# Order of the halving, of the transposed reads and of two small VectorE operations in an eight-image attention pipeline

**Trace summary.** The page is one execution under the profiler, slowest core; times in us unless marked ns, Lnnn a source line. Parts: engine busy times, 40 slices in busy tenths (PEclk is TensorE's granted clock), DMA queues, the critical chain, the costliest instruction groups (busy, mean ns, idle before and its releaser), DMA issues.

```text
span 258.4 us, 3993 instructions; the slowest of 8 cores (251.0 to 258.4 us)
## 1 busy us (share of the span) xinstructions
PE 246.5 (95%) x1281; PEld 204.7 (79%) x1281; DVE 223.6 (87%) x431; ACT 175.6 (68%) x316; POOL 171.9 (67%) x254
## 2 busy tenths in 40 slices
PE   7999999999799989999999999999699999999994
PEld 6978878877687867888888888788488788888894
DVE  2699996888899979999999998999679989888693
ACT  1258976756779746887679777873668768678550
POOL 4519553797799957999499958997299916410200
PEclk9999999999999999999999999999889999999999
DMA  5800499588939995799848995798949999692241
GB/s 146 258 3 4 162 140 289 91 237 186 159 106 211 280 225 97 244 254 254 166 109 278 207 244 90 266 154 208 234 136 256 221 262 172 205 231 54 62 164 41
DMA packets 80149, 45.88 MB, mean 178 GB/s; under 512 B 71808, under 2 KB 73600, under 8 KB 80128
## 3 DMA queue, kind: packets, MB, share of 16 engines
q1 hardware_dynamic: 78472, 41.69, 70.2%
q10 hardware_dynamic: 1656, 3.93, 6.1%
HBM read 6.82 MB, written 20.97 MB: 108 GB/s over the span
## 4 chain that ended last, share of the span: by engine, by line
PE 59%; DVE 14%; DMA 8%; issue 6%; POOL 5%; ACT 3%; SPq 3%; ACTq 1%; POOLq 0%; DVEq 0%
PE ps_out L969 7%; PE ps_out L971 7%; PE ps_out L970 7%; PE ps_scores L1055 6%; PE ps_scores L1056 6%; PE ps_scores L1058 6%; DMA probs<-planes 6%; DVE ps_scores L1372 5%; PE ps_trans L1091 4%; PE ps_scores L942 3%; PE ps_front L1016 3%; DVE probs_t_low L1411 3%; DMA planes<-halves 2%; POOL halves L664 2%; SPq L560 2%
## 5 line engine op out<-in xcount | busy, mean ns | idle before, releaser
L664 POOL COPY halves<-probs 128x512 uint16<-128x512 uint16 x136 | 90.1, 708 | 5.5 <-ACT probs L868 5.4
L868 ACT ACTIVATE probs<-ps_scores,neg_max 128x1024 f32<-128x1024 f32 x62 | 69.2, 1116 | 33.7 <-DVE neg_max L1372 33.4
L1372 DVE CUSTOM_DVE_ANT_0 ps_scores<-ps_scores,row_term 128x1024 f32<-128x1024 f32 x62 | 76.0, 1226 | 5.3 <-PE ps_scores L1058 4.2
L969 PE MATMUL ps_out<-probs_t_high,v_high 128*128 128x512 f32 (+1 forms) x118 | 51.2, 434 | 6.2 <-DVE scaled L1431 4.5
L1411 DVE TENSOR_TENSOR probs_t_low<-probs,probs_t_high 128x512 fp32r<-128x512 f32 (+1 forms) x54 | 51.8, 960 | 0.0
L1055 PE MATMUL ps_scores<-hn_s_high,g_high 128*128 128x512 f32 x122 | 50.3, 412 | 0.0
L1056 PE MATMUL ps_scores<-hn_s_low,g_high 128*128 128x512 f32 x122 | 48.0, 394 | 0.0
L971 PE MATMUL ps_out<-probs_t_high,v_low 128*128 128x512 f32 (+1 forms) x118 | 46.4, 393 | 0.0
L843 ACT ACTIVATE probs_t_high<-probs 128x512 fp32r<-128x512 f32 (+1 forms) x54 | 38.9, 721 | 10.9 <-DMA probs<-planes 10.1
L970 PE MATMUL ps_out<-probs_t_low,v_high 128*128 128x512 f32 (+1 forms) x118 | 45.9, 389 | 0.0
L685 POOL TENSOR_TENSOR image<-scaled,image 128x512 f32<-128x512 f32 x14 | 19.2, 1376 | 35.7 <-DVE scaled L1431 35.6
(11 more groups left out here) (178 smaller groups left out, 368.3 us busy)
## 6 DMA issues: line engine op xcount, KB each, us to landing
planes<-halves SPq DMA_DIRECT2D x34, 512.0 KB, 4.7
scale<-inverses ACTq DMA_DIRECT2D x6, 512.0 KB, 5.2
image<-in_x SPq DMA_DIRECT2D x3, 512.0 KB, 7.9
out<-image SPq DMA_DIRECT2D x3, 512.0 KB, 6.4
scale<-inverses SPq DMA_DIRECT2D x2, 512.0 KB, 4.7
inverses<-inv_rows ACTq DMA_DIRECT2D x6, 128.0 KB
probs<-planes SPq DMA_TRANSPOSE x34, 6.7
image<-in_x SPq DMA_DIRECT2D x2, 256.0 KB, 3.4
```

The lines of the kernel that those rows point to most:

```text
L664: pool.tensor_copy(halves[n % PLANES][:, :, keys], words[:, :, keys]).then_inc(halves_ready, 1)
L868: act.activation(probs[parity][:, tile, :], scores_banks(a, tile)[:, :], ACT.Exp, scale=-1.0, bias=neg_max[parity][:, tile:tile + 1], accu ...
L969: pe.matmul(ps, stationary[HIGH], moving[HIGH], start=start, stop=False)
L1372: dve.tensor_tensor_reduce(out=banks[:, :], in0=banks[:, :], in1=row_term[parity][:, tile:tile + 1].broadcast_to([P, N]), scale=-1.0, scal ...
```

**Starting point.**

| what | before |
|---|---|
| time, median of 3 runs | 271.7 us (257.56 to 272.11) |
| the profiled execution's own time | 260.08 us |
| its span on the slowest core (core 2) | 258.4 us |
| spans of the eight cores | 251.0 to 258.4 us |
| granted TensorE clock, core 2 / the others | 0.991 / 0.999 to 1.000 |
| PE (TensorE) busy | 246.5 us, 95% |
| DVE (VectorE) busy | 223.6 us, 87% |
| ACT (ScalarE) busy | 175.6 us, 68% |
| POOL (GpSimd) busy | 171.9 us, 67% |
| chain that ended last: PE / DVE / DMA / POOL | 59% / 14% / 8% / 5% |

**Task.**

```python
def block(x, ...):                       # twice: 32 groups, then 8 groups
    hn = group_norm(x, w, b)             # x: 32 images, 128 channels, 32x32 = 1024 tokens
    q, k, v = wq@hn + bq, wk@hn + bk, wv@hn + bv
    attn = softmax(q.T @ k * C**-0.5)    # 1024 x 1024 for each image
    return x + wo @ (v @ attn.T) + bo
x = block(x, L0...); x = block(x, L1...)
```

**Modification.** In SyncE's order, the transposed read of tile 2 is issued straight after that of tile 1, before the halves of tile 4 are written. In GpSimd's order of each step from 2 on, tile 0 is halved ahead of `output(1, a - 2)` and of the rstd, gain and shift. The addition `output(0, 0)` goes from step 2 into step 1. On VectorE, the reciprocals and inverse rows of block 1 come behind the maxima and the low parts of slot 0 of step 2 and no longer ahead of them.

```diff
@@ SyncE, order of a block b
                     write_halves(b, tile)
                     if i == 1 and b >= IMAGES + 2:
                         store(b - IMAGES - 2)
-                    if i:
+                    if i and tile != 4:
                         fetch_transposed(b, tiles[i - 1])
+                    if tile == 2:
+                        fetch_transposed(b, tile)
                 fetch_transposed(b, tiles[-1])
@@ GpSimd, order of a step a
                     biased(0)
+                    output(0, 0)
                     biased(1)
                     return
                 if after:
                     group_squares(a + 1, after.block)
                     group_variances(a + 1, after.block)
-                if a == 2:
-                    output(0, 0)
+                halve_if(0)
                 output(1, a - 2)
                 if after:
                     reciprocal_of_scattered(a + 1)
                     gain_and_shift(a + 1, after.block)
-                halve_if(0)
                 halve_if(1)
@@ VectorE, order of a step a
-                    if a > 1 and slot == 0:
+                    if a > 2 and slot == 0:
                         reciprocals(a - 1)
                         inverse_rows(a - 1)
...
                     if turn_in(a, slot):
                         low_probs(*turn_in(a, slot))
+                    if (a, slot) == (2, 0):
+                        reciprocals(1)
+                        inverse_rows(1)
```

**Forecast.** TensorE, busy for 95% of the span, was taken to set the time. Of its 4.18 us of waits 3.5 were counted as won: 271.7 - 3.5 = 268.2 us, predicted as 268 us, range 252.5 to 272.5 us.

**Effect.** Change in run time: +2.5%.

The changed kernel takes 265.61 us, the median of 6 runs (263.67 to 267.28 us); the kernel before took 271.72 us, the median of 6 (257.56 to 272.34 us). These medians can't be divided by each other: four of the six runs before lie at 271.7 to 272.3 us, with some of the cores at a lower granted TensorE clock, and two at 257.56 and 260.42 us; over the undisturbed runs alone the ratio of after to before is 1.0247, 95% interval 1.0162 to 1.0331. **The change made the kernel about 2.5% slower**; slower is clear, and whether by more than 2% the interval leaves open.

The account below looks back on a forecast made before the run.

Parts of the forecast that it names:

- the statement that in the steps without a wait for a read the change does nothing: Outside steps 3 and 6: nothing waits for the transposed reads there, so no gain or loss was expected.
- The gain of 3.5 us: Start of steps 3 and 6: 3.5 of TensorE's 4.18 us of waiting counted as won, the rest turning into another wait.
- The waits at the start of steps 3 and 6: ScalarE waited 3.31 and 4.25 us for a transposed read, VectorE's scaled output came late, and TensorE stood 1.62 and 2.56 us.
- The moved reciprocals: On VectorE: moving them was to free some 0.6 us at a place of little weight.
- The other side: GpSimd's tile 0 (2.7 us) ahead of gain and shift: normalisation 1.5 us late in each of six steps, about 281 us.
- The starting point of the sum: The time before the change, 271.7 us, from which the forecast subtracted its 3.5 us.

**Why the prediction was wrong.**

**The step that failed is the statement that in the steps without a wait for a read the change does nothing.** The prediction judged each engine's order by who waits for whom, and left out that two engines may hold each other up with no semaphore between them. The main cause of the 2.5% is that GpSimd, once it halves tile 0 before it adds the output and makes the gain and shift, runs its 1.29 us two-input operations at the very moment at which VectorE makes the low parts of the moved tiles (the subtractions, with both inputs in SBUF, that split the probabilities coming back from DRAM). Such a low part takes 0.67 us alone and 1.67 us when it starts just behind a GpSimd operation. The 54 of them went from 50.3 to 62.6 us in sum (medians of the cores), and a middle step from 28.2 to 30.5 us. With that one reordering undone and the rest kept, they took 50.5 us and the spans of the cores came back to 252.9 to 255.0 us; with that reordering alone in the kernel before, they took 61.7 us and the spans were 258.7 to 260.1 us. With the GpSimd operations cut into quarters, the low parts took 52.0 us in the unchanged new order, and a middle step 28.6 us.

The meetings repeat by themselves. GpSimd's pattern, a 1.29 us operation and the halving of a tile, comes every 3.94 us (140.52, 144.46, 148.40 us). Before, the low parts of slots 4, 5 and 6 of a middle step came 3.0 and 3.2 us apart (109.72, 112.74 and 115.95 us), so they slid past GpSimd's operations and met at most an end. Each meeting adds 1.0 us, which makes a slot 3.94 us long too, and the next low part meets the next operation. A shift of 1.5 us was enough to fall into this: GpSimd's first subtraction of a step began 1.4 us behind the low part of slot 4 before, and now begins 0.16 us ahead of it.

**The gain of 3.5 us was read from one core.** The waits at the start of steps 3 and 6, TensorE idle for 1.62 and 2.56 us, are those of core 2, the slowest, which stood 5.4 us above the median of the cores. On cores 1, 4 and 6 TensorE had no wait of 0.7 us or more from step 3 on. ScalarE waited for the reads on every core (4.1 to 10.1 us, median 6.8 us), and in steps where the prediction saw no wait too (1.20 and 1.07 us at the start of steps 5 and 7 of core 2), mostly without TensorE standing behind it. The general pace of 28.2 us a step is that of TensorE's own work: on core 2 it was busy for 28.20 of 28.20 us of a middle step.

**What healed the waits is mostly what made the loss.** ScalarE's waits for the reads fell to 0.6 us or less on every core. With the halving of tile 0 put back and the new read order kept, a median of 4.3 us remained (0.8 to 8.0 us); with that halving alone and the old read order, 0.5 us remained (0 to 3.1 us). The longer steps of 30.5 us aren't the reason: with GpSimd's operations cut into quarters the middle steps last 28.6 us, and from step 3 on no core waits as long as 0.1 us in all. So it was mostly the early halving that brought the reads in time, and the same early halving brought the meetings. With it put back the median span was 253.65 us, no better than the 253.0 us before.

**The moved reciprocals were held to be of little weight; they cost time in step 2.** They feed a transfer that ScalarE's own queue issues, and ScalarE can't go on to its next work before it has issued it. In the kernel before, the inverse rows were ready at 64.25 us and the issue ran beside an exponential of ScalarE:

```profile
65.46 1.12 ACTq L499 DMA_DIRECT2D inverses<-inv_rows  x1
```

ScalarE's next activation (`g_high`) began at 66.62 us there. The chain of waits of the changed kernel shows the new order (start, length, piece):

```profile
64.92 0.86 DVE probs_t_low L1412
65.94 0.46 DVE inv_rows L1389
66.41 1.11 ACTq L499
67.57 0.70 ACT g_high L827
```

The low part ahead of it comes 0.87 us earlier than before (64.84 against 65.71 us), and `g_high` still comes 0.95 us later. TensorE's timeline shows what it came to:

```profile
69.19 0.91 PE L1017 MATMUL ps_front<-ext_t,hn 128*128 128x130 f32 x6 [1.62 <-DVE g_low L1363]
```

The kernel with the halving put back has this wait too (1.63 us) and takes 30.7 us for step 2, against 28.9 us before; the kernel before and the one with the early halving alone lack it. So of the 2.4 us that step 2 lost, some 1.8 us come without any meeting, and they also use up what shorter waits give elsewhere (step 6 took 28.4 us with the halving put back and 29.2 us before). That the reciprocals and not the moved addition make this wait is read from the chain; it wasn't tried alone.

**The other side was named with the wrong mechanism.** The prediction feared a late gain and shift, and so a late normalisation, with about 281 us. In the changed kernel ScalarE's normalisation waited for a shift for 0.3 us in all, as in the kernel before; the loss came through VectorE.

**The starting point of the sum was wrong as well.** It took 3.5 us from the median of 271.7 us. The comparison rests on the runs at 257.56 and 260.42 us, and the range of 252.5 to 272.5 us held 265.61 us only because it was wide: it was drawn around a gain, and the kernel got slower by about 2.5%, where slower by over 2% had been given a chance of 0.07. That the time fell inside the range is luck.

**What to carry to other kernels.**

Before you move work on GpSimd, list what VectorE does with two inputs from SBUF and look where in time the two would meet; waits by semaphore don't show this, but the length of one and the same operation does (0.67 against 1.67 us). Count GpSimd's copies too, which hold VectorE for a shorter time. In a pipeline with fixed slots such a meeting can repeat from slot to slot, as here three times in a step, and filling an idle stretch of an engine off the critical path may cost more than the idle time. Where the order can't be had otherwise, cut the holder's operations: here quarters brought the middle step from 30.5 to 28.6 us, still above the 28.2 us before. And read a wait on all cores before you count it as a gain.

**What the runs showed of the hardware.**

**Who starts first holds the other.** A two-input low part that starts 0.16 us behind GpSimd's 1.29 us operation ends 0.54 us behind that one's end, nearly its own full length of 0.67 us. It goes the other way as well. GpSimd's rstd, a single column, takes 0.55 us in the kernel before; in the changed kernel it starts in the middle of a low part:

```profile
100.68 1.27 POOL L646 TENSOR_TENSOR rstd<-scattered,minus_half 128x1 f32<-128x1 f32 x1
```

The Trainium skill, SBUF — State Buffer, section "Who interferes with whom", says that a VectorE instruction with two SBUF inputs contends with a GpSimd instruction that reads SBUF, that one with at most one SBUF input outside the two-port modes doesn't, and that the order of issue decides who blocks. The traces agree with the three: 1.67 us against 0.67 us, 0.69 us for the subtraction from PSUM inside a GpSimd operation, and GpSimd held in its turn. But not every meeting costs the rest of the first one's recorded time. GpSimd's rstd in the kernel before (127.78 us, 0.55 us long) began 0.16 us ahead of a low part of 128x768, and that took 0.94 us, as without a meeting.

**GpSimd's copies hold VectorE too, for less.** A low part of 128x768 takes 0.95 us where it meets nothing and 1.28 us where it begins 0.14 us behind a copy of the halves of 0.61 us (106.32 us, kernel before). This is in both kernels alike (1.27 us in the changed one) and so is no part of the difference.

**Short operations are dear on GpSimd.** A 128x128 subtraction took 448 ns at the least, where 128x512 took 1.29 us, and four of them that were not held lasted 1.72 us. GpSimd had idle time for the cut: it was busy for 184.7 of 258.5 us with it.

**TensorE's clock fell after a stand in mid-kernel.** Windows of 10 us of the kernel with GpSimd's operations in quarters (busy us of PE, PEld, DVE, ACT and POOL, then the granted clock, the DMA share and GB/s):

```profile
60.00:70.00 10.00, 6.82 (x33) 4.84 (x31) 6.18 (x15) 4.18 (x8) 9.30 (x18) 0.97 0.84 198
70.00:80.00 10.00, 8.66 (x35) 7.29 (x36) 7.44 (x15) 6.72 (x13) 7.19 (x16) 0.69 0.39 131
80.00:90.00 10.00, 9.51 (x48) 7.65 (x47) 8.86 (x15) 7.60 (x14) 9.35 (x17) 1.00 1.03 205
```

In the first, TensorE is idle for 3.00 us at one piece and busy for 6.82 us, and a second idle time of 1.53 us begins there and ends at 71.34 us. In the next the granted clock is 0.69, a mean over time at 1.2 and at 2.4 GHz, and a product of 128x512 takes 0.63 us and not 0.39 us; the clock is back at 1.00 in the third. The changed kernel, with idle times of 0.95 and 1.62 us in the same stretch, kept 1.00. In the kernel before, core 2 had 0.83 from 180 to 190 us, where TensorE stood for 2.56 us. So a wait of some 3 us costs more than itself here.
